# Halving the load of x and the store of the result over two queues, and moving the decay powers and the sixth gated value, in a layer of two mixture-of-experts halves and a decayed retrieval

## The diff under test

x is loaded by token tile, tile 0 on SyncE's queue and tile 1 on ScalarE's, ahead of the identity and the parameters; each tile has its own semaphore. The result is stored by tile likewise: tile 1 is finished first and is issued by ScalarE then, tile 0 by SyncE when both are done. The decay powers move on ScalarE from behind pair 11 to behind pair 15. On VectorE the sixth gated value (expert 5) is made ahead of the low split of pair 14 in place of behind it, and its addition comes after the loop; this holds for both phases.

```diff
--- before.py
+++ after.py
@@ -44,7 +44,7 @@
 
 GATES_T_AT = (3, 4)
 GATES_EVAC_AT = (3, 2)
-GATE_AT = (8, 9, 10, 11, 12, 14)
+GATE_AT = (8, 9, 10, 11, 12, 13)
 GATE_HALVES = 2
 
 WHOLE, IN_BANK, IN_SBUF = range(3)
@@ -65,7 +65,7 @@
 CASTS_AT = {0: ((3, 0),), 1: ((3, 1),), 2: ((4, 0), (4, 1)), 3: ((5, 0),), 4: ((5, 1),),
             5: ((6, 0),), 6: ((6, 1),), 9: ((7, 0),), 10: ((7, 1),)}
 DMA_CASTS = (0, 1)
-DPOW_AT = 11
+DPOW_AT = NPAIR - 1
 CASTS_AHEAD_OF = 7
 
 
@@ -163,8 +163,9 @@
         context_ps = (up_ps[3][:, 0:P], side[0][:, 0:P])
 
 
-        x_in, ident_in, wattn_in, params_in, shapes_in = (
-            sem(n) for n in ("x_in", "ident_in", "wattn_in", "params_in", "shapes_in"))
+        x_in = [sem(f"x_in{t}") for t in range(TL)]
+        ident_in, wattn_in, params_in, shapes_in = (
+            sem(n) for n in ("ident_in", "wattn_in", "params_in", "shapes_in"))
         w_in = [sem(f"w_in{e}") for e in range(NE)]
         zeros_set, mhalf_set = sem("zeros_set"), sem("mhalf_set")
         whi_in = {e: sem(f"whi_in{e}") for e in DMA_CASTS}
@@ -199,7 +200,7 @@
         qk_scale_done, key_scale_done, row_scale_done = (
             sem(n) for n in ("qk_scale_done", "key_scale_done", "row_scale_done"))
         rsc_ready, pT_done, r_ready, rx_done = (sem(n) for n in ("rsc_ready", "pT_done", "r_ready", "rx_done"))
-        stored = sem("stored")
+        stored = [sem(f"stored{t}") for t in range(TL)]
 
         block = ctx.enter_context(nc.Block())
 
@@ -253,7 +254,7 @@
 
         @block.sync
         def _(sp):
-            sp.dma_start(xs[:, :, :], x).then_inc(x_in, 16)
+            sp.dma_start(xs[:, 0, :], x[:, 0, :]).then_inc(x_in[0], 16)
             sp.dma_start(wattn[:, :], attn_weights).then_inc(wattn_in, 16)
             for e in range(NE):
                 sp.dma_start(wraw[:, e, :, :], experts[:, e, :, :]).then_inc(w_in[e], 16)
@@ -269,8 +270,9 @@
                     sp.dma_start(shp[:, :, :, :], decay_shapes).then_inc(shapes_in, 16)
 
             sp.wait_ge(x_done, TL)
-            sp.dma_start(out, xs[:, :, :]).then_inc(stored, 16)
-            sp.wait_ge(stored, 16)
+            sp.dma_start(out[:, 0, :], xs[:, 0, :]).then_inc(stored[0], 16)
+            for t in range(TL):
+                sp.wait_ge(stored[t], 16)
 
         @block.tensor
         def _(pe):
@@ -465,8 +467,8 @@
             fill(WARM)
 
             pe.wait_ge(ident_in, 16)
-            pe.wait_ge(x_in, 16)
             for t in range(TL):
+                pe.wait_ge(x_in[t], 16)
                 last = pe.transpose(down_ps[1][:, tile(t)], xs[:, t, :], ident)
             last.then_inc(xT_ready, 1)
             fill(FILL["xT"])
@@ -553,6 +555,7 @@
                 act.copy(gT[:, :], side[1][0:NE, 0:SEQ]).then_inc(gT_done, 1)
 
 
+            act.dma_start(xs[:, 1, :], x[:, 1, :]).then_inc(x_in[1], 16)
             act.dma_start(ident, identity).then_inc(ident_in, 16)
             act.dma_start(pcol[:, :], params).then_inc(params_in, 16)
             act.preload_act_table_set("natural_log_exp_and_others")
@@ -590,6 +593,8 @@
                     for t in (1, 0):
                         act.wait_ge(center_done, 1 + TL - t)
                         act.activation(xs[:, t, :], fold_ps[t], ACT.Copy, scale=0.5).then_inc(xs_done, 1)
+            act.wait_ge(x_done, 1)
+            act.dma_start(out[:, 1, :], xs[:, 1, :]).then_inc(stored[1], 16)
 
         @block.vector
         def _(dve):
@@ -780,8 +785,8 @@
                     norm_stats(2, t)
 
             dve.memset(zeros[:, :].bitcast(F32), 0.0).then_inc(zeros_set, 1)
-            dve.wait_ge(x_in, 16)
             for t in range(TL):
+                dve.wait_ge(x_in[t], 16)
                 norm_stats(0, t)
             normalise(0)
             dve.wait_ge(params_in, 16)
@@ -813,9 +818,11 @@
                     for e in range(NE - 2):
                         if p == GATE_AT[e]:
                             gate(k, e)
-                            add(k, e)
+                            if e < NE - 3:
+                                add(k, e)
                     if k and p == 0:
                         gate_norm(k)
+                add(k, NE - 3)
                 gate(k, NE - 2)
                 add(k, NE - 2)
                 finish(k)
```

## The program it belongs to

```python
def _L0_attn_ref(x, decay_logit, out_scale, q_scale, k_scale):
    scores = jnp.einsum('btv,bsv->bts', x * q_scale, x * k_scale)
    diff = pos[None, :] - pos[:, None]
    weights = sigmoid(decay_logit) ** jnp.maximum(diff - 1.0, 0.0) * (diff > 0)
    return jnp.einsum('bts,bsv->btv', scores * weights, x) * out_scale

def _L0_ffn_ref(x, Wq, bq, Wk, bk, Wv, bv, Wo, bo, Wg, bg, W1, b1, W2, b2):
    q, k, v = x @ Wq + bq, x @ Wk + bk, x @ Wv + bv
    attn = softmax(einsum('bqh,bkh->bqk', q, k) / sqrt(H))
    x = x + einsum('bqk,bkh->bqh', attn, v) @ Wo + bo
    gates = softmax(x @ Wg + bg)                              # 8 experts, all of them used
    hmid = relu(einsum('bsh,ehd->bsed', x, W1) + b1)          # H = 128, D = 512
    eout = einsum('bsed,edh->bseh', hmid, W2) + b2
    return x + einsum('bse,bseh->bsh', gates, eout)

x = L0_attn_x                                                 # (8, 256, 128) float32
x = x + 0.5 * _L0_ffn_ref(_layernorm(x), ...)
x = x + _L0_attn_ref(_layernorm(x), ...)
x = x + 0.5 * _L0_ffn_ref(_layernorm(x), ...)                 # the same weights again
```

## The kernel as it stood

| | before |
|---|---|
| time, median of 3 runs (lowest to highest) | 80.91 us (80.77 to 80.92) |
| time of the profiled execution | 80.98 us |
| its span on the slowest core | 79.2 us |
| spans of the eight cores | 78.5 to 79.2 us |
| TensorE matmul busy | 73.8 us (93%) |
| VectorE busy | 54.4 us (69%) |
| ScalarE busy | 52.5 us (66%) |
| GpSimd busy | 25.2 us (32%) |
| granted TensorE clock | 0.996 to 1.0 on all cores |

### Its profile

How to read it: one execution, slowest core, us unless ns; L and a number is a source line. 1 busy time by engine, 2 the same in 40 slices (tenths; PEclk the granted TensorE clock), 3 DMA queues, 4 the chain that set the end, 5 groups by cost and what they waited for, 6 DMA issues and landing times.

```text
span 79.2 us, 1583 instructions; the slowest of 8 cores (78.5 to 79.2 us)
## 1 busy us (share of the span) xinstructions
PE 73.8 (93%) x547; PEld 69.1 (87%) x547; DVE 54.4 (69%) x147; ACT 52.5 (66%) x131; POOL 25.2 (32%) x30
## 2 busy tenths in 40 slices
PE   4999999989999999998999699999999999999970
PEld 4988988869999999987799579899999999999950
DVE  1267736890398696997789457367857789999850
ACT  1434643899999999996060256439999998997000
POOL 1034000999999955499530300000000000000000
PEclk9999999999999999999999999999999999999999
DMA  0999999993039949700000000000006900000001
GB/s 5 273 156 178 296 315 352 306 368 126 4 56 228 394 113 226 259 0 0 0 0 0 0 0 0 0 0 8 0 4 168 356 15 0 0 0 4 0 0 66
DMA packets 2919, 8.46 MB, mean 107 GB/s; under 512 B 464, under 2 KB 864, under 8 KB 2912
## 3 DMA queue, kind: packets, MB, share of 16 engines
q1 hardware_dynamic: 2336, 7.23, 31.2%
q0 software_dynamic: 288, 1.05, 4.8%
q10 hardware_dynamic: 288, 0.09, 0.5%
HBM read 8.22 MB, written 0.15 MB: 106 GB/s over the span
## 4 chain that ended last, share of the span: by engine, by line
PE 50%; ACT 24%; DVE 9%; issue 8%; DMA 3%; POOL 2%; POOLq 1%; DVEq 0%; ACTq 0%
ACT up_ps L538 10%; ACT whi L495 7%; PE down_ps L415 5%; PE down_ps L412 5%; PE down_ps L411 5%; PE up_ps L364 5%; PE up_ps L365 4%; PE up_ps L370 4%; DMA xs<-x_rows 3%; PE up_ps L351 3%; ACT hF L538 3%; PE down_ps L312 2%; ACT hhi L545 2%; PE down_ps L399 2%; PE up_ps L280 2%
## 5 line engine op out<-in xcount | busy, mean ns | idle before, releaser
L844 POOL TENSOR_TENSOR wlo<-wraw,whi 128x512 fp32r<-128x512 f32 (+1 forms) x16 | 19.8, 1272 | 9.9 <-ACT whi L495 8.2
L538 ACT ACTIVATE hF<-up_ps,pcol 128x256 f32<-128x256 f32 x42 | 17.3, 472 | 2.1 <-PE up_ps L351 1.9
L364 PE MATMUL up_ps<-zhi,wlo 128*128 128x256 f32 x54 | 16.0, 297 | 0.0
L415 PE MATMUL down_ps<-hlo,whi 128*128 128x256 f32 x52 | 14.8, 285 | 0.5 <-DVE hlo L680 0.5
L365 PE MATMUL up_ps<-zhi,whi 128*128 128x256 f32 x54 | 15.1, 280 | 0.0
L370 PE MATMUL up_ps<-zlo,whi 128*128 128x256 f32 x54 | 15.1, 279 | 0.0
L411 PE MATMUL down_ps<-hhi,wlo 128*128 128x256 f32 x52 | 14.7, 284 | 0.0
L412 PE MATMUL down_ps<-hhi,whi 128*128 128x256 f32 x52 | 14.6, 281 | 0.0
L680 DVE TENSOR_TENSOR hlo<-hF,hhi 128x512 fp32r<-128x512 f32 x15 | 10.2, 688 | 2.9 <-ACT hhi L545 2.5
L280 PE MATMUL up_ps<-zeros 128*128 128x256 f32 x55 | 10.5, 338 | 1.2 <-DVE zeros L782 1.2
L415 PEld LDWEIGHTS down_ps<-hlo,whi 128*128 128x128 f32 x52 | 9.8, 188 | 0.9 <-DVE hlo L680 0.9
(11 more groups left out here) (128 smaller groups left out, 115.6 us busy)
## 6 DMA issues: line engine op xcount, KB each, us to landing
wraw<-experts SPq DMA_DIRECT2D x8, 512.0 KB, 11.3
gbc<-gate_rows SPq DMA_DIRECT2D x4, 512.0 KB, 5.3
whi<-experts POOLq DMA_DIRECT2D x2, 512.0 KB, 6.4
shp<-decay_shapes SPq DMA_DIRECT2D x1, 384.0 KB, 6.5
wattn<-attn_weights SPq DMA_DIRECT2D x1, 260.0 KB, 4.0
xs<-x_rows SPq DMA_DIRECT2D x1, 128.0 KB, 2.7
out_rows<-xs SPq DMA_DIRECT2D x1, 128.0 KB, 1.7
ident_t<-identity ACTq DMA_DIRECT2D x1, 64.0 KB, 2.9
```

Of the source, the lines that this page charges most:

```text
L364: pe.matmul(dst, w1lo[:, e, tile(d)], zhi[:, :], start=True, stop=False)
L415: last = pe.matmul(dst, w2hi[:, e, tile(d)], hlo[:, slot(k, p), cols], start=False, stop=(d == DQ - 1))
L538: act.activation(h, up, ACT.Relu, bias=pcol[:, COL_B1 + n:COL_B1 + n + 1]).then_inc(relu_done, 1)
L844: pool.tensor_tensor(wlo[:, e, n, cols], wraw[:, e, n, cols], whi[:, e, n, cols].bitcast(F32), ALU.subtract).then_inc((w1lo_done, w2lo_don ...
```

## On the chip

Slower: a run takes 5.9% more time than it did.

| | before | after |
|---|---|---|
| time, median (lowest to highest) | 80.91 us (80.77 to 82.35, 4 runs) | 85.74 us (85.37 to 86.06, 4 runs) |
| ratio, 95% interval | | 1.059 (1.0553 to 1.0627) |
| span of the slowest core in the profiled execution | 79.2 us | 83.9 us |
| spans of the eight cores | 78.5 to 79.2 us | 82.2 to 83.9 us |

What follows compares the result with a forecast made beforehand. TensorE was taken to bound most of the span, but not the first phase's tail. Tail -0.2, start -0.1, store -0.1 and parameters +0.1 summed to -0.3 us, so 80.6 us, range 80.15 to 81.0 us.

Steps and rivals of the forecast that it cites:

- The parameters come at about 5.8 us: Kernel start: issued 0.4 us later, 4.2 us to landing, parameters come after VectorE's read at 5.56 us, costing 0.1 to 0.2 us.
- The slower case: Kernel start: parameters land 0.6 to 0.8 us later, x on the second queue no earlier; 81.2 us; chance of slower 0.16.
- About 0.2 us in the first phase's tail: First phase's tail: moving the 0.62 us exponential out of ScalarE's queue ahead of the last three pairs gains about 0.2 us.
- The second phase absorbs its 0.1 us: Second phase: the same swap costs VectorE some 0.1 us, which its later 0.56 us wait absorbs.
- 0.1 us off the store: Kernel end: storing by halves gains 0.1 us, the second half still being issued at the old moment.
- 0.1 us off the start: Kernel start: loading x in halves gains 0.1 us, since the first statistics can begin on half of x.

## Review

### Why the prediction was wrong

**The main cause.** The change puts a load of half of x ahead of the identity and the parameters on ScalarE's queue. Each issue takes 0.40 to 0.45 us, so the parameters' issue moves from 1.16 to 1.65 us, and with that to the wrong side of SyncE's issue of the first expert (512 KB) at 1.63 us. They then land only when that expert is in: 7.0 to 8.5 us after their issue in place of 3.6 to 5.2 us, 0.2 to 0.5 us behind the expert on each of the eight cores. The copy ahead of the query product waits for them behind the small operations that read them, and it starts at 10.53 us in place of 6.70 us. Issuing the first expert at 2.51 us, with everything else as changed, brought the parameters back to 3.9 to 4.5 us; delaying the parameters to 1.97 us in the old kernel, with x in one piece, gave the whole loss, 87.45 us against 81.75 us. It is the order of issue against the large load on the other queue that costs. The first reading, that the transfer put ahead in the same queue costs by itself, failed in these two runs.

The records of the DMA packets show how the parameters come to wait. Core 7, the old kernel from 3 to 4 us and the changed one from 6 to 7 us (q1 is SyncE's queue, q10 ScalarE's: packets, MB, share of the 16 DMA engines):

```profile
q1 hardware_dynamic: 105, 0.23, 126.4%
q10 hardware_dynamic: 88, 0.02, 14.1%
...
q1 hardware_dynamic: 56, 0.21, 89.2%
q10 hardware_dynamic: 42, 0.01, 4.2%
```

**"The parameters come at about 5.8 us" (wrong, the step that failed).** The prediction named the right transfer and the right reader. It moved the landing by the delay of the issue, 0.4 us, and gave 0.1 to 0.2 us back for it, with the 4.2 us from issue to landing taken as a constant: it became 8.5 us on core 7, where it had been 5.2 us. Measured, 0.49 us of delay at the issue became 3.83 us at the copy on core 7. The slower case it did name had the parameters 0.6 to 0.8 us late and 81.2 us, also far short. The trace of the kernel before held the warning: the parameters were issued at 1.16 us and the first expert at 1.62 us, so that one more issue of 0.4 to 0.45 us ahead was enough to swap the two.

**What wasn't in the sum: the clock.** While TensorE waits for the identity and then the parameters it does little. The granted clock of core 7, in stretches of the changed kernel (the stretch, its length in us, busy us and instructions of PE, PEld, DVE, ACT and POOL, granted clock as a share of 2.4 GHz, DMA share, GB/s):

```profile
7.00:9.00 2.00, 0.70 (x7) 0.51 (x5) 0.00 (x0) 0.65 (x2) 0.00 (x0) 0.86 0.94 201
9.00:11.00 2.00, 0.73 (x3) 0.65 (x3) 0.76 (x7) 0.00 (x0) 0.31 (x1) 0.50 1.06 355
11.00:13.00 2.00, 2.00 (x10) 2.00 (x11) 1.00 (x5) 0.39 (x2) 0.52 (x2) 0.50 0.96 320
13.00:15.00 2.00, 2.00 (x11) 2.00 (x11) 0.91 (x3) 1.00 (x4) 0.00 (x0) 0.50 1.03 315
15.00:17.00 2.00, 2.00 (x17) 1.86 (x15) 1.05 (x5) 1.18 (x5) 0.00 (x0) 0.93 1.02 371
```

It stands at 0.50, the level of 1.2 GHz, up to 15 us, and the way from the copy to the first z (the first rows that leave the small attention) takes 7.29 us in place of 5.59 us. That is 1.70 us of the loss. With 20 matmuls on zeros ahead of TensorE's wait for the parameters the same way took 5.59 us on five of the eight cores, in place of 7.2 to 7.7 us. The Trainium skill's page "TensorE: Matmul & The Clock Gate" (section "Part 1: The HAM clock gate (the "warmup" mystery)") has the clock fall to half when TensorE isn't busy; the trace agrees.

**"About 0.2 us in the first phase's tail" (right in kind, too small).** Taking the exponential (0.62 us) out of ScalarE's queue ahead of the last three pairs, and making the sixth gated value in VectorE's 0.52 us of idle time, gave 0.38 us in the loop of core 7 and 0.21 us behind it, 0.59 us together. The second part was missed: the gated value done earlier also brings forward VectorE's last additions, on core 7 from 25.90 to 24.99 us behind the first z. With x loaded in one piece and the rest of the change kept, the part behind the loop gained its 0.20 us on every core, but the loop gained 0.23 to 0.40 us on four cores and nothing on the other four, core 7 among them. So this gain isn't there in every execution, and of the 0.59 us less is left in the time. The decay mask was done 1.9 us ahead of its reader on core 7 (2.3 us before the change); on four other cores it came 0.8 to 1.4 us later, counted from the first z, and no reader waited for it.

**"The second phase absorbs its 0.1 us" (right).** The loop of the second phase took 24.34 us on core 7 in both kernels.

**"0.1 us off the store" (right, a little small).** From the last rows to the end 2.67 us became 2.49 us: the first half is issued 0.25 us ahead of the second, and each lands 1.6 us after its issue where the whole took 1.7 us.

**"0.1 us off the start" (lost behind the wait).** The later of x's halves landed 2.5 us after its issue on the mean of the eight cores, the whole 2.8 us before. That is 0.3 us sooner, and it buys nothing when the parameters come at 10 us.

**The sum.** 3.83 + 1.70 - 0.38 - 0.21 + 0.04 - 0.18 = 4.80 us on core 7; the median went from 80.91 to 85.74 us. With the load put back and the rest of the change kept, the kernel took 80.88 us where the old one took 81.14 us on the same chip, a ratio of 0.9947 (0.9924 to 0.997), that is 0.4 us: close to the 0.3 us that had been forecast. The load alone turned this into a loss.

**What stays open.** The packet records don't name the engine of the sixteen, so the turns on one engine are inferred from the counts of all; and no run gave the parameters another number of packets, which would test whether it is their count, not their bytes, that sets the landing. The identity's part isn't separated in size. In the changed kernel it lands 0.2 to 0.4 us behind the attention weights, with which it is issued (1.17 and 1.16 us), where it had landed 0.2 us behind x. With the first expert issued behind the parameters, and these on time again, the identity still landed 1.7 to 2.4 us later than in the old kernel on seven of the eight cores, and two of the four cores with the full clock were 1.6 to 1.9 us longer than the other two.

### What to carry to other kernels

At the start of a kernel, write down the issue moments of all queues on one time line, and see for each small load that is needed early which large load stands just ahead of it, on any queue. One issue more ahead of it costs 0.4 us of its own, and may carry it past a large one, which here cost ten times as much. If x is to be loaded in halves, the small loads have to stay ahead of the first large one; and a transfer's time to landing is no constant that a later issue carries along.

### What the runs showed of the hardware that was not expected

- A 28 KB load issued 0.02 to 0.34 us behind a 512 KB load on another queue landed 0.2 to 0.5 us behind it; issued ahead of it, it landed 2.0 to 4.8 us ahead of it. Both are 128 packets, of 224 and of 4096 bytes.
- A table load of ScalarE (1.28 us) written ahead of a DMA issue in ScalarE's program didn't delay the issue: 1.16 and 1.19 us.
- The column of the granted clock isn't enough on every core. On core 4 of the changed kernel it shows 1.00 throughout, while the first two pairs of matmuls behind the copy took as long as on core 7 (0.80 and 0.63 us), where it shows 0.50:

```profile
9.38 0.80 PE L300 MATMUL down_ps<-uT,wattn 128*128 128x128 f32 x2
9.97 0.63 PE L301 MATMUL down_ps<-uT,wattn 128*128 128x128 f32 x2
```

In the kernel before, the same two pairs took 0.49 and 0.39 us on core 4. The duration of a matmul, compared with that of the same one in another run, told the clock where the column didn't.
